# Scan layer and Strassen-like feed-forward: the Silu-times-up chain, the down blocks and the down weights' sums change their places

### Which function is being tuned?

```python
# D = 1024, N = 256, HIDDEN = 3072, u: (4, 4096, 1024) f32
lam = sigmoid(u @ Wl.T + bl)
Bu = u @ Wb.T
h_t = lam_t * h_(t-1) + Bu_t            # scan over 4096 steps
x = layernorm(u + H @ Wc.T + u * Dp)
# int weights from -127 to 127, scaled by 1/127
gate, up = x @ w_gate.T, x @ w_up.T
out = layernorm(x + (silu(gate) * up) @ w_down.T)
```

### What was edited?

1. The four down blocks of a group go one after the next group's first gate block, two after its up block, one after its second gate block (`DOWN_AT`). The loads of the next down weights are issued a block later.
2. GpSimd makes the sums of the down weights, in the two blocks of a group's last unit; VectorE did.
3. `hidden_a` and `hidden_b` (Silu times up, and the sums) run in the next gate block, ahead of P6's sum and behind it; ScalarE's casts (`high`) stand behind its copies of P1 and P5 there, and the low parts follow. For the last unit of a half they stay at the end of the up block.
4. VectorE makes the sums of the next gate and up weights at the beginning and at the end of the up block.
5. The last group's first down block multiplies units 0 and 1 for P1, P6, P5 and P4 before it waits for unit 2's low part.
6. In the scan part ScalarE copies the transposes (`x_copy`) and splits u ahead of the normalization, `x_sums_hi` comes ahead of the Sigmoid, and VectorE makes the odd low part a slot later.

```diff
+DOWN_AT = {(0, "gate"): (0,), (0, "up"): (1, 2), (1, "gate"): (3,),
+           (1, "up"): (), (2, "gate"): (), (2, "up"): ()}
...
-            BLOCKS.append(("gate", _m, _U))
-            if _u == 0 and _n:
-                BLOCKS.append(("down", _m, _n - 1, 0))
-            BLOCKS.append(("up", _m, _U))
-            if _u == 0 and _n:
-                BLOCKS += [("down", _m, _n - 1, q) for q in range(1, 4)]
+            for _kind in ("gate", "up"):
+                BLOCKS.append((_kind, _m, _U))
+                BLOCKS += [("down", _m, _n - 1, q) for q in DOWN_AT[_u, _kind] if _n]
...  gpsimd; sum_wd is the function that VectorE had
-                    if u == 1 and w == 0:
+                    if u == 1 and w == 1:
...
+                    if u == 2 and w == 0:
+                        sum_wd(G, 0)
+                        sum_wd(G, 1)
+                    if u == 2 and w == 1:
+                        sum_wd(G, 2)
...  tensor, down blocks
+                    ends = at[0] == 0 and n == NG - 1
+                    if ends:
+
+                        for idx in (P1, P6, P5, P4):
+                            down_free(idx, k, i)
+                            down_units(idx, G, at[0], range(GU - 1))
                         e.wait_ge(s_hlo, 2 * GU * (G + 1) - 1)
...  scalar, scan part
-                    e.wait_ge(s_xlo, q // 2 * 2)
+                    e.wait_ge(s_xlo, q - 1)
...
+                if 2 <= q < NQ + 2:
+                    x_copy(q - 2)
+                if k + 1 < NT:
+                    u_split(k + 1, j)
                 if 1 <= q <= NQ:
                     norm(q - 1, (q - 1) % NXB)
...  scalar, gate and up blocks
+            def high(U, half):
+
+                o, n = ((0, 4), (4, 3))[half]
+                e.wait_ge(s_S, 4 * U + 2 + 2 * half)
+                if half == 0 and U >= NSL:
+                    e.wait_ge(s_dq, 28 * ((U - NSL) // GU + 1))
+                e.copy(out=part(hh[U % NSL], o, n), in_=part(hF, o, n)).then_inc(s_hhi, 1)
...
+                        if idx == P1 and left is not None:
+                            high(left, 0)
+                        if idx == P5 and left is not None:
+                            high(left, 1)
+                            left = None
...  vector, gate and up blocks
+            def hidden_a(U):
+
+                e.wait_ge(s_c22, 2 * U + 2)
+                e.wait_ge(s_silu, 4 * U + 2)
+                e.tensor_tensor(out=h22, in0=g_sb[1][:, :], in1=h22, op=OP.mult).then_inc(s_h, 1)
+                e.wait_ge(s_c12, 2 * U + 2)
+                e.wait_ge(s_silu, 4 * U + 3)
+                e.tensor_tensor(out=h12, in0=h12, in1=S1, op=OP.mult).then_inc(s_h, 1)
+                e.wait_ge(s_h, 4 * U + 3)
+                e.tensor_tensor(out=S1, in0=h12, in1=h22, op=OP.add).then_inc(s_S, 1)
+                e.tensor_tensor(out=S3, in0=h11, in1=h12, op=OP.subtract).then_inc(s_S, 1)
+
+            def hidden_b(U):
...
+                e.tensor_tensor(out=S2, in0=S1, in1=h11, op=OP.subtract).then_inc(s_S, 1)
...
+                e.tensor_tensor(out=h21, in0=g_sb[3][:, :], in1=h21, op=OP.mult).then_inc(s_h, 1)
...
+                e.tensor_tensor(out=S4, in0=h21, in1=S2, op=OP.subtract).then_inc(s_S, 1)
...
+                        if idx == P1 and left is not None:
+                            hidden_a(left)
+                        if idx == P1 and (w == 1 or i == 0):
+                            if i + 1 < len(K_GU):
+                                sum_gu(i + 1)
                         if idx == P6:
...
                             if left is not None:
-                                low(left, 1)
-                                left = None
+                                hidden_b(left)
+                                low(left, 0)
+                                left_low, left = left, None
+                            elif left_low is not None:
+                                low(left_low, 1)
+                                left_low = None
...
-                        if idx == P2 and i + 1 < len(K_GU):
-                            sum_gu(i + 1)
...
-                    if (u, w) in ((1, 1), (2, 0), (2, 1)):
-                        sum_wd(G, (2 * u + w) - 3)
+                    if w == 1 and i + 2 < len(K_GU):
+                        sum_gu(i + 2)
```

More of the change, by code:

```diff
@@ L187, in build_nc @@
         d_wd = [S(f"wd_in{k}") for k in range(GU)]
+        s_wq = S("w_sum_pool")
         s_ws, s_wgc, s_wdc = S("w_sum"), S("wgu_sums"), S("wd_sums")
@@ L368, in load_wd, with sum_wd @@
                 e.dma_start(out=part(wd[u], 0, 4), in_=wd_h[(G * GU + u) % NU]).then_inc(d_wd[u], 16)
+            n_wq = 0
+            def sum_wd(G, u):
+                nonlocal n_wq
+                t = wd[u]
+                e.wait_ge(d_wd[u], 16 * (G + 1))
+                e.tensor_tensor(out=part(t, 4), in0=part(t, 3), in1=part(t, 0), op=OP.subtract).then_inc(s_wq, 1)
+                e.wait_ge(s_wq, n_wq + 1)
+                e.tensor_tensor(out=part(t, 5), in0=part(t, 2), in1=part(t, 4), op=OP.subtract).then_inc(s_wq, 1)
+                e.tensor_tensor(out=part(t, 3), in0=part(t, 2), in1=part(t, 3), op=OP.subtract).then_inc(s_wq, 1)
+                e.wait_ge(s_wq, n_wq + 3)
+                e.tensor_tensor(out=part(t, 6), in0=part(t, 5), in1=part(t, 1), op=OP.subtract).then_inc(s_wdc, 1)
+                n_wq += 3
             def slot(s):
@@ L472, in rows, with down_free, down_units @@
                     x_transpose(q - 1)
+            def down_free(idx, k, i):
+                if idx == P1 and i >= 1:
+                    e.wait_ge(s_r11, i)
+                if idx == P6 and i >= 1:
+                    e.wait_ge(s_w, K_DN[i - 1] + 1)
+                if idx == P5 and i >= 1:
+                    e.wait_ge(s_r12, i)
+                if idx == P4 and i >= 1:
+                    e.wait_ge(s_r21, i)
+                if idx == P2:
+                    e.wait_ge(s_p1, k + 1)
+                if idx == P7:
+                    e.wait_ge(s_v, k + 1)
+                if idx == P3:
+                    e.wait_ge(s_p5, k + 1)
+            def down_units(idx, G, q, units):
+                for u in units:
+                    for lo in range(2):
+                        o = (lo * 7 + H_OP[idx]) * F5 + q * P
+                        t = e.matmul(bank(4 + BANK[idx]), hh[(G * GU + u) % NSL][:, o:o + P],
+                                     part(wd[u], D_OP[idx]),
+                                     start=u == 0 and lo == 0 and not GOES_ON[idx],
+                                     stop=u == GU - 1 and lo == 1, skip_group_check=GOES_ON[idx])
+                return t
             for j4 in range(4):
@@ L540, in _ @@
                         e.wait_ge(s_wdc, GU * (G + 1))
+                        e.wait_ge(s_hlo, 2 * GU * (G + 1) - (2 if n == NG - 1 else 1))
+                    ends = at[0] == 0 and n == NG - 1
[3 more added lines that the diff above has]
+                            down_units(idx, G, at[0], range(GU - 1))
                         e.wait_ge(s_hlo, 2 * GU * (G + 1) - 1)
@@ L544, in _ @@
                             e.wait_ge(s_hlo, 2 * GU * (G + 1))
[L545 to L566, removed]
+                        if not ends or GOES_ON[idx]:
+                            down_free(idx, k, i)
+                            t = down_units(idx, G, at[0], range(GU))
+                        else:
+                            t = down_units(idx, G, at[0], [GU - 1])
                         t.then_inc(s_dq, 1)
@@ L607, in slot @@
                 q = s - S_Y
+                if 2 <= q < NQ + 2:
+                    x_copy(q - 2)
+                if k + 1 < NT:
+                    u_split(k + 1, j)
                 if 1 <= q <= NQ:
                     norm(q - 1, (q - 1) % NXB)
-                if 2 <= q < NQ + 2:
-                    x_copy(q - 2)
+                if 2 <= q < NQ + 2 and q % 2 == 1:
+                    x_sums_hi(q - 2)
                 if k < NT:
@@ L618, in slot @@
                                      bias=bl_sb[:, j:j + 1], scale=1.0).then_inc(s_sig, 1)
-                    if k + 1 < NT:
-                        u_split(k + 1, j)
                     if k == 1 and j == 2:
@@ L623, in slot @@
                         e.copy(out=wc_hi[:, :], in_=wcf[:, :]).then_inc(s_wc, 1)
-                if 2 <= q < NQ + 2 and q % 2 == 1:
-                    x_sums_hi(q - 2)
                 if k < NT and j >= 2 and k >= NPRE:
@@ L669, in _ @@
                                          scale=SCALE).then_inc(s_silu, 1)
[L670 to L675, removed]
-                        if w == 1 and idx == P4:
-                            e.wait_ge(s_S, 4 * U + 4)
-                            e.copy(out=part(hh[U % NSL], 4, 3), in_=part(hF, 4, 3)).then_inc(s_hhi, 1)
+                        if idx == P1 and left is not None:
+                            high(left, 0)
+                        if idx == P5 and left is not None:
+                            high(left, 1)
```

(50 more changed lines are left out.)

### What does the profiler show before the change?

One profiled execution on the slowest core, in us unless ns is written; L12 is line 12 of the kernel. 1 busy time (PEld: TensorE's weight loads), 2 busy tenths in 40 slices (PEclk: granted clock), 3 DMA queues, 4 the chain that ended last, 5 costly groups with the idle time before them and its releaser, 6 DMA issues.

```text
span 1340.0 us, 16263 instructions; the slowest of 8 cores (1329.7 to 1340.0 us)
## 1 busy us (share of the span) xinstructions
PE 1156.9 (86%) x5120; PEld 513.1 (38%) x5120; DVE 832.3 (62%) x1177; ACT 364.9 (27%) x439; POOL 272.0 (20%) x300
## 2 busy tenths in 40 slices
PE   6899877778589898989989968999898989989965
PEld 2344333334234343434434323444343434434422
DVE  2532466467667658666764766667648666764765
ACT  3332333343422213222311223222113212311222
POOL 0103543331001210140023024001210140023024
PEclk9999997988789999999999989999999999999988
DMA  8535431544390483347138576731483347138204
GB/s 211 150 91 129 126 110 63 141 133 134 120 164 16 138 195 62 79 136 147 32 79 206 93 237 197 126 54 18 140 200 53 79 135 148 32 80 212 56 32 157
DMA packets 46595, 157.81 MB, mean 118 GB/s; under 512 B 4656, under 2 KB 4656, under 8 KB 46000
## 3 DMA queue, kind: packets, MB, share of 16 engines
q1 hardware_dynamic: 36144, 119.03, 28.1%
q0 software_dynamic: 10368, 37.75, 19.0%
HBM read 145.23 MB, written 49.28 MB: 145 GB/s over the span
## 4 chain that ended last, share of the span: by engine, by line
PE 52%; DVE 21%; issue 15%; ACT 4%; DMA 4%; POOL 3%; DVEq 1%; ACTq 0%; POOLq 0%; SPq 0%
PE pp L525 26%; PE pp L562 18%; PE pp L432 8%; DVE hh L829 2%; DVE stat L744 2%; DMA wgu<-wgu 1%; DVE w_sb L868 1%; DVE g L887 1%; DVE hF L872 1%; DVE hF L901 1%; DVE hF L882 1%; DVE hF L890 1%; ACT bf L590 1%; POOL rstd L352 1%; DVE xb L791 1%
## 5 line engine op out<-in xcount | busy, mean ns | idle before, releaser
L525 PE MATMUL pp<-X,wgu 128*128 128x512 bf16 x2688 | 610.4, 389 | 49.9 <-ACT p L650 37.0
L525 PEld LDWEIGHTS pp<-X,wgu 128*128 128x128 f16 x2688 | 266.5, 100 | 389.7 <-issue 93.0
L562 PE MATMUL pp<-wd,hh 128*128 128x512 f16 x1344 | 309.2, 392 | 48.8 <-DVE wd L821 21.8
L562 PEld LDWEIGHTS pp<-wd,hh 128*128 128x128 bf16 x1344 | 134.4, 101 | 221.6 <-issue 75.4
L417 POOL TENSOR_TENSOR xb<-xb,p 128x512 f32<-128x512 f32 x32 | 49.3, 1542 | 386.2 <-ACT p L691 344.9
L432 PE MATMUL pp<-u_hi,w_hi 128*128 128x512 bf16 x256 | 101.3, 396 | 23.6 <-DVE u_lo L704 17.9
L675 ACT CAST hh<-hF 128x2048 bf16<-128x2048 f32 x24 | 45.6, 1899 | 212.1 <-DVE hF L890 212.1
L432 PE MATMUL pp<-u_lo,w_hi 128*128 128x512 bf16 x256 | 101.1, 395 | 0.0
L432 PE MATMUL pp<-u_hi,w_lo 128*128 128x512 bf16 x256 | 100.7, 393 | 0.0
L362 POOL DMA_DIRECT2D wgu<-wgu x48 | 26.7, 557 | 352.5 <-PE pp L525 351.5
L829 DVE TENSOR_TENSOR hh<-hF,hh 128x2048 bf16<-128x2048 f32 (+1 forms) x48 | 96.7, 2017 | 0.0
(11 more groups left out here) (87 smaller groups left out, 1186.8 us busy)
## 6 DMA issues: line engine op xcount, KB each, us to landing
x_s<-xb SPq DMA_DIRECT2D x64, 512.0 KB, 5.2
xb<-x_s SPq DMA_DIRECT2D x64, 512.0 KB, 5.1
wgu<-wgu POOLq DMA_DIRECT2D x48, 512.0 KB, 7.3
wd<-wd POOLq DMA_DIRECT2D x24, 512.0 KB, 15.7
uf<-ut_pre SPq DMA_DIRECT2D x16, 512.0 KB, 6.5
uf<-ut_main SPq DMA_DIRECT2D x16, 512.0 KB, 5.1
xb<-u_main SPq DMA_DIRECT2D x16, 512.0 KB, 6.0
out<-xb SPq DMA_DIRECT2D x16, 512.0 KB, 2.9
```

Of the source, the lines that this page charges most:

```text
L525: t = e.matmul(bank(BANK[idx]).rearrange("p (g t) -> p g t", g=4), wgu[i % NW][:, o:o + P], x_rhs(X_OP[idx], lo, dc), start=dc == 0 and lo ...
L562: t = e.matmul(bank(4 + BANK[idx]), hh[(G * GU + u) % NSL][:, o:o + P], part(wd[u], D_OP[idx]), start=u == 0 and lo == 0 and not GOES_ON[idx],
```

### How fast was the old version?

| | |
|---|---|
| time, median of 3 runs | 1342.45 us (1341.36 to 1359.42) |
| profiled execution, its time | 1342.2 us |
| its span, slowest core | 1340.0 us, granted clock 0.943 |
| PE busy | 1156.9 us (86%) |
| DVE busy | 832.3 us (62%) |
| ACT busy | 364.9 us (27%) |
| POOL busy | 272.0 us (20%) |
| 56 matmuls from 676.07 us on (one gate or up block) | 12.25 us |
| granted clock, 658.50 to 667.00 us | 0.81 |
| DVE hF<-w_sb,p at 649.22 us (128x512, all in SBUF) | 0.69 us |
| wd loads, issue to landing, median | 15.7 us |

### What happened to the run time?

The kernel now needs 5.9% less time.

The changed kernel took 1264.18 us (median of 3 runs, 1259.91 to 1264.34) against 1342.45: the ratio is 0.9411, with a 95% interval from 0.9365 to 0.9456. That is 78 us less.

A forecast was written before the change was run, and what follows sets the result against it. TensorE was taken to set the end, busy 1156.9 of 1340.0 us. The terms, 30 + 18 + 10 + 10 + 15 - 20 = 63 us saved, gave 1279 us, range 1245 to 1318.

The forecast's parts named there:

- Waits for ScalarE's copies: Feed-forward part: moving the Silu-times-up chain and casts behind ScalarE's copy removes about 30 us, and 18 before down blocks.
- GpSimd's sums: Last gate block of a group: 96 added GpSimd operations slow VectorE's moved chain, costing 2.5 us in 8 groups, 20 us.
- The scan part: Transposes wait 37.6 us for ScalarE's copy; copying earlier may save 15 us, the next wait being close behind.
- The last down blocks: They wait for VectorE; without weight sums there and with two thirds of four products early, about half goes: 10 us.
- The clock: Some stalls before feed-forward blocks also lower TensorE's granted clock, 1.7 us more for 32 matmuls; counted as 10 us in all.
- The strongest way to no gain: Each of 96 GpSimd operations holds VectorE 1.1 us; most reaches TensorE, 105 us, eating the 83 gained: 1364 us.

### Why the forecast time held although its terms did not

The main cause: the change gains 141 us by three things, and one thing, the weight sums on GpSimd, takes 63 back. Each row of the table adds one thing to the row above it; idle and busy are TensorE's, from each kernel's profile (that of the last row lacks the records of 22 of 5120 matmuls).

| kernel | us | idle | busy | granted clock |
|---|---|---|---|---|
| before | 1342.45 | 183.1 | 1156.9 | 0.943 |
| and the scan part's new order | 1291.96 | 154.6 | 1137.3 | 0.962 |
| and the feed-forward part's other rearrangements (one run) | 1264.46 | 131.8 | 1130.8 | 0.972 |
| and the chain in the next gate block | 1201.58 | 82.9 | 1115.5 | 0.978 |
| and the weight sums on GpSimd: the changed kernel | 1264.18 | 130.5 | 1132.0 | 0.962 |

- **Waits for ScalarE's copies, forecast 30 + 18 us and part of 10 us for the clock: the mechanism was right, and the size nearly.** The Silu-times-up chain and the casts stood ahead of ScalarE's copy of the next block's first product. With the chain moved those waits fell from 58.5 us to 2.8. Some 16 of these went with the other rearrangements. With the sums on VectorE, the move of the chain alone took the kernel from 1264.5 to 1201.6 us: 49 us less idle time and 15 us less for the same matmuls.
- **GpSimd's sums, forecast as 2.5 us in each of 8 groups, 20 us: mis-sized by a factor of three.** The cause was named rightly: VectorE's instructions take longer beside GpSimd's, ahead of the sum that TensorE needs. But all four instructions of the moved chain were hit, 1.45 to 1.63 us each instead of 0.68, together with the sums of gate and up weights ahead of them. TensorE waited 6.5 us in six of the groups, 5.7 in one and 2.9 in one, and it ran slower behind the wait (56 matmuls in 14.4 us for 12.25). With the sums on VectorE the kernel took 1201.58 us, 62.6 less: 47.6 us of idle time and the rest the clock.
- **The scan part, forecast 15 us: mis-sized by a factor of three, the other way.** The forecast looked at one wait, 37.6 us of transposes waiting for ScalarE's copy, and supposed that the next one would take most of it back. For that wait it was near: with the new order alone 24.7 us of it stay, now for the normalization. What it left out is what stands beside that wait: TensorE's waits for VectorE's and GpSimd's results ahead of the rows and the projection fell by 18 us too, and its 5120 matmuls took 19.6 us less, at a granted clock of 0.962 instead of 0.943. A group of 128 rows took 9.7 us instead of 13.8. The new order alone took the kernel to 1291.96 us (ratio 0.9627, 0.9602 to 0.9652); put back in the changed kernel it cost 47 us. About half of it is one swap, the copy ahead of the next normalization (23 us less alone, one run). With that swap alone the copy waits for VectorE's odd low part, and with the whole order it doesn't; that this wait is the other half was not run by itself.
- **The last down blocks, forecast 10 us: right, by the waits.** The waits there were 27.3 us before, 21.8 of them for the weight sums, and 17.3 after, for the low part and for `v_sb`. This was not run by itself.
- **The clock, forecast 10 us: mis-sized by a factor of four.** From the first to the fourth row of the table the same 5120 matmuls took 41.4 us less, as the mean granted clock rose from 0.943 to 0.978. Of that 19.6 us came with the scan part's order, whose waits the forecast gave no clock term, 15.3 with the chain and 6.5 with the other rearrangements.
- **The 28 us of the rearrangements that are neither chain nor scan** (down blocks spread, the next weights' sums at the block's edges, two thirds of four products early) were not taken apart. With them TensorE's idle time fell by 22.8 us, 16 of that in the waits for ScalarE's copies (37.0 to 25.7, and 21.5 to 16.4), and its matmuls took 6.5 us less.
- **The strongest way to no gain (each of the 96 sums holds VectorE for 1.1 us and most of it, 105 us, reaches TensorE: 1364 us)** did not happen, but its mechanism is the one that decides between 1264 and 1202 us. The hold itself was near: VectorE's other instructions took 91 us longer with the sums on GpSimd, 0.94 us for each. Less of it reached TensorE, which waited at most 0.3 us for the sums that fell into an up block. With the chain left at the end of the up block and the sums on GpSimd, the kernel took 1341.03 us (ratio 1.0002, 0.9992 to 1.0012): there the same sums ate the whole gain of everything else.

So the gains came to 141 us where 83 were forecast, and 31 of the missing 58 are the clock's; the cost came to 63 where 20 were. That two errors of 58 and 43 us nearly cancel is luck: the forecast time was right to 15 us, but not by its sum.

The Trainium skill says in "SBUF — State Buffer", section "Who interferes with whom", that a VectorE instruction with two SBUF inputs contends with a GpSimd instruction that reads SBUF, that the port pair the two engines share is an exclusive lock, and that a VectorE instruction with at most one SBUF input, outside the two-port modes, does not contend. This case's traces agree: a VectorE sum with two SBUF operands took 1.63 us beside GpSimd and 0.68 alone, and with the chain back at the end of the up block a sum with one operand in PSUM took 0.67 us while GpSimd's sum was running.

### What carries over to other kernels?

In this kernel, work given to GpSimd was not free for VectorE: 96 small sums that VectorE does in 40.6 us (4 of 0.42 to 0.43 us for each of 24) took GpSimd 127.6 us, held VectorE for longer than they had saved, and cost 63 us, because they fell on the chain that TensorE waits for.

Where an engine takes its instructions in the order of the program, as ScalarE's copy stood behind a waiting normalization here, put what others wait for ahead of what itself waits: one swap of two ScalarE instructions was worth 23 us.

Do not price a wait in a loop by its own total alone. Ask which other waits of the loop's round fall with it (a group of rows went from 13.8 to 9.7 us), and what TensorE's clock gives back: 41 of the 141 us gained here were the same matmuls taking less time.

### What was not expected of the hardware?

- VectorE and GpSimd took turns instruction by instruction: 1.63 us for a 128x512 f32 sum of VectorE's that takes 0.68 alone, and GpSimd's f16 sums stretched from 1.16 to 1.3 to 1.6 us as well.
- GpSimd gained little from two-byte data: 1.16 us for a 128x512 f16 sum with little beside it, against 1.26 for f32, where VectorE needs 0.42 and 0.68 or 0.69.
- A wait of 6.5 us cost TensorE some 2 us more behind it: 56 matmuls in 14.4 us at a mean granted clock of 0.85, where they take 12.25 at 1.00.
